# A gated recurrence on Trainium2: the candidate gate split into two tiles and one, and r's products moved ahead of z's

### What does this kernel compute?

```python
# x: (32, 14, 14, 384) f32; shown: what step the recurrence takes
seq = gn(x).reshape(32, 196, 384)
x_zrn = transpose(einsum("bnc,dc->bnd", seq, Wx) + bx, (1, 0, 2))   # Wx (1152, 384)

def step(h, xz):                        # h: (32, 384)
    h_zrn = h @ Wh.T + bh               # Wh (1152, 384)
    x_z, x_r, x_n = split(xz, 3)
    h_z, h_r, h_n = split(h_zrn, 3)
    z = sigmoid(x_z + h_z)
    r = sigmoid(x_r + h_r)
    ncand = tanh(x_n + r * h_n)
    h_new = (1 - z) * ncand + z * h
    return h_new, h_new

_, hs = scan(step, zeros((32, 384)), x_zrn)
x = x + einsum("bnc,dc->bnd", transpose(hs, (1, 0, 2)), Wp)
...
# second layer (depthwise convolution, selective scan in four directions, norm, gate): not touched
```

### What does the change do?

The sum of n and its tanh are taken in two pieces: tiles 0 and 1 (in n's bank) and tile 2, which now lies in r's bank behind the copies of r's tiles. z's last tile moves from r's bank to z's bank of the other set. The distance of the copies goes from 48 to 52 columns. On TensorE the low products of z's tiles 0 and 1 move behind r's high products, n's first low products leave out tile 2, and n's tile 2 comes after z's last tile, once r's sigmoid has read r's bank. On VectorE the scan of n's tile 2 stands ahead of the first scan of the new state. On ScalarE the sigmoid of z's last tile stands between the two tanh; bias and input of n are placed in two pieces.

```diff
--- before.py
+++ after.py
@@ -67,8 +67,8 @@
 W_TOP = 2.0 ** 14
 H_SCALE = 2.0 ** 15
 SUM_AT = 432
-Z_LAST_AT = 36
-COPY_PITCH = 48
+Z_LAST_AT = N_LAST_AT = 36
+COPY_PITCH = 52
 LOW_COPIES, HIGH_COPIES, LAST_COPIES = 6, 4, 8
 
 FIRST_TOKENS = 34
@@ -269,7 +269,7 @@
             "xproj_done", "xproj_used", "factors_ready", "biases_loaded", "bias_in", "x_placed",
             "rz_bias_ready", "z_diag_ready", "z_input_step", "z_input_done",
             "r_done", "z_done", "z_last_done", "n_done", "r_sum", "z_sum", "n_sum", "r_gate", "candidate",
-            "h_high_first", "h_new_first", "h_low_first", "z_last_gate", "h_high", "h_new", "h_low", "h_kept",
+            "n_first_done", "n_sum_first", "z_gate", "candidate_first", "h_high_first", "h_new_first", "h_low_first", "h_high", "h_new", "h_low", "h_kept",
 
             "yproj_ready", "x1_ready", "stats_ready", "gn_step", "g1_ready",
             "g2_ready", "counts_ready", "rstd_ready", "shift_ready", "xhat_even", "xhat_odd", "state_whole", "state_halves", "gate_done", "gate_kept", "pad_ready",
@@ -287,7 +287,8 @@
         def copies(t, gate, m, n):
 
             width = SLOT if gate == N_GATE else RZ_SLOT
-            return ps[:, 3 * (t % 2) + gate, 0:n * COPY_PITCH].rearrange("p (r c) -> p r c", r=n)[:, :, m * B * width:(m + 1) * B * width
+            bank, at = (R_GATE, N_LAST_AT) if (gate, m) == (N_GATE, Z_SUMMED) else (gate, m * B * width)
+            return ps[:, 3 * (t % 2) + bank, 0:n * COPY_PITCH].rearrange("p (r c) -> p r c", r=n)[:, :, at:at + B * width
                 ].rearrange("p r (b q) -> p r b q", q=width)
 
         def gate_slots(t, gate, at=0):
@@ -295,12 +296,16 @@
             width = SLOT if gate == N_GATE else RZ_SLOT
             return ps[:, 3 * (t % 2) + gate, at:at + SEQ * width].rearrange("p (c q) -> p c q", q=width)
 
+        def n_last_slots(t, at=0):
+
+            return ps[:, 3 * (t % 2) + R_GATE, at + N_LAST_AT:at + N_LAST_AT + B * SLOT].rearrange("p (c q) -> p c q", q=SLOT)
+
         def z_last_sums(t):
 
-            return ps[:, 3 * ((t + 1) % 2) + R_GATE, Z_LAST_AT:Z_LAST_AT + B]
+            return ps[:, 3 * ((t + 1) % 2) + Z_GATE, Z_LAST_AT:Z_LAST_AT + B]
 
         def z_last_copies(t, n):
-            return ps[:, 3 * ((t + 1) % 2) + R_GATE, 0:n * COPY_PITCH].rearrange("p (r c) -> p r c", r=n)[:, :, Z_LAST_AT:Z_LAST_AT + B]
+            return ps[:, 3 * ((t + 1) % 2) + Z_GATE, 0:n * COPY_PITCH].rearrange("p (r c) -> p r c", r=n)[:, :, Z_LAST_AT:Z_LAST_AT + B]
 
         def gate_sums(t, gate):
             return gate_slots(t, gate, SUM_AT)
@@ -843,17 +848,20 @@
                 dve.wait_ge(s["z_done"], t + 1)
                 summed(t, Z_GATE, rz_factors, s["z_sum"], Z_SUMMED * B)
 
+                dve.wait_ge(s["n_first_done"], t + 1)
+                dve.wait_ge(s["r_gate"], t + 1)
+                summed(t, N_GATE, n_factors, s["n_sum_first"], Z_SUMMED * B)
+
                 dve.wait_ge(s["n_done"], t + 1)
-                dve.wait_ge(s["r_gate"], t + 1)
-                summed(t, N_GATE, n_factors, s["n_sum"])
-
-                dve.wait_ge(s["candidate"], t + 1)
+                dve.tensor_tensor_scan(row(n_last_slots(t, SUM_AT)), row(n_factors[:, Z_LAST, :]), row(n_last_slots(t)), 0.0, ALU.mult, ALU.add
+                    ).then_inc(s["n_sum"], 1)
+
+                dve.wait_ge(s["candidate_first"], t + 1)
                 if t:
                     dve.wait_ge(s["h_kept"], 2 * t)
-                dve.wait_ge(s["z_last_done"], t + 1)
                 state(h_parts, FIRST_H).then_inc(s["h_high_first"], 1)
                 state(h_terms, FIRST_H).then_inc(s["h_new_first"], 1)
-                dve.wait_ge(s["z_last_gate"], t + 1)
+                dve.wait_ge(s["candidate"], t + 1)
                 state(h_parts, Z_LAST).then_inc(s["h_high"], 1)
                 state(h_terms, Z_LAST).then_inc(s["h_new"], 1)
                 dve.wait_ge(s["h_new_first"], t + 1)
@@ -1021,8 +1029,11 @@
             act.wait_ge(s["biases_loaded"], 32)
 
             for parity in range(2):
-                act.activation(gate_slots(parity, N_GATE)[:, :, S_BIAS].rearrange("p (k b) -> p k b", k=KC),
-                               bh_sb[:, N_GATE * KC:(N_GATE + 1) * KC].unsqueeze(2).broadcast_to([128, KC, B]), ACT.Copy
+                act.activation(gate_slots(parity, N_GATE)[:, FIRST_H, S_BIAS].rearrange("p (k b) -> p k b", k=Z_SUMMED),
+                               bh_sb[:, N_GATE * KC:N_GATE * KC + Z_SUMMED].unsqueeze(2).broadcast_to([128, Z_SUMMED, B]), ACT.Copy
+                               ).then_inc(s["bias_in"], 1)
+                act.activation(n_last_slots(parity)[:, :, S_BIAS],
+                               bh_sb[:, N_GATE * KC + Z_SUMMED:(N_GATE + 1) * KC].broadcast_to([128, B]), ACT.Copy
                                ).then_inc(s["bias_in"], 1)
             act.wait_ge(s["a_gn"], 9)
             act.activation(grstd[:, :], gsum[:, :], ACT.Ln).then_inc(s["a_rstd"], 1)
@@ -1075,7 +1086,8 @@
                 first = 3 * (t % 2)
                 act.activation(ps[:, first:first + 2, 0:SEQ * RZ_SLOT].rearrange("p g (c q) -> p g c q", q=RZ_SLOT)[:, :, :, RZ_X],
                                xg[:, R_GATE:Z_GATE + 1, t, :], ACT.Copy).then_inc(s["x_placed"], 1)
-                act.activation(gate_slots(t, N_GATE)[:, :, S_X], xg[:, N_GATE, t, :], ACT.Copy).then_inc(s["x_placed"], 1)
+                act.activation(gate_slots(t, N_GATE)[:, FIRST_H, S_X], xg[:, N_GATE, t, FIRST_H], ACT.Copy).then_inc(s["x_placed"], 1)
+                act.activation(n_last_slots(t)[:, :, S_X], xg[:, N_GATE, t, Z_LAST], ACT.Copy).then_inc(s["x_placed"], 1)
 
             act.wait_ge(s["rz_bias_ready"], 1)
             HIGH_AFTER = (4, 5, 7)
@@ -1095,12 +1107,13 @@
 
                 act.wait_ge(s["z_sum"], t + 1)
                 act.activation(h_factors[:, 0:Z_SUMMED * B, H_NEW], gate_sums(t, Z_GATE)[:, 0:Z_SUMMED * B, RZ_X], ACT.Sigmoid,
-                               scale=-1.0)
+                               scale=-1.0).then_inc(s["z_gate"], 1)
+                act.wait_ge(s["n_sum_first"], t + 1)
+                act.activation(h_terms[:, FIRST_H, H_CAND], gate_sums(t, N_GATE)[:, FIRST_H, S_X], ACT.Tanh).then_inc(s["candidate_first"], 1)
+                act.wait_ge(s["z_last_done"], t + 1)
+                act.activation(h_factors[:, Z_LAST, H_NEW], z_last_sums(t), ACT.Sigmoid, scale=minus_unscale[:, 0:1])
                 act.wait_ge(s["n_sum"], t + 1)
-                act.activation(h_terms[:, :, H_CAND], gate_sums(t, N_GATE)[:, :, S_X], ACT.Tanh).then_inc(s["candidate"], 1)
-                act.wait_ge(s["z_last_done"], t + 1)
-                act.activation(h_factors[:, Z_LAST, H_NEW], z_last_sums(t), ACT.Sigmoid, scale=minus_unscale[:, 0:1]
-                    ).then_inc(s["z_last_gate"], 1)
+                act.activation(h_terms[:, Z_LAST, H_CAND], n_last_slots(t, SUM_AT)[:, :, S_X], ACT.Tanh).then_inc(s["candidate"], 1)
                 if t + 2 < T:
 
                     act.wait_ge(s["z_input_done"], t + 2)
@@ -1442,7 +1455,7 @@
 
 
             pe.wait_ge(s["ident_ready"], 1)
-            pe.wait_ge(s["bias_in"], 2)
+            pe.wait_ge(s["bias_in"], 4)
 
             def largest_weight_row():
 
@@ -1534,33 +1547,36 @@
             pe.wait_ge(s["z_diag_ready"], 1)
             pe.wait_ge(s["w_low"], len(GATES))
             pe.wait_ge(s["factors_ready"], FACTOR_STEPS)
-            pe.wait_ge(s["x_placed"], 4)
+            pe.wait_ge(s["x_placed"], 6)
             z_last_input(0)
             for t in range(T):
 
                 if t:
                     pe.wait_ge(s["h_high_first"], t)
-                    pe.wait_ge(s["x_placed"], 2 * (t + 1))
-                weights_low(t, Z_GATE, range(Z_SUMMED), FIRST_TILES)
-                weights_low(t, N_GATE, range(KC), FIRST_TILES)
+                    pe.wait_ge(s["x_placed"], 3 * (t + 1))
+                weights_low(t, R_GATE, range(KC), FIRST_TILES)
+                weights_low(t, N_GATE, range(Z_SUMMED), FIRST_TILES)
                 if t:
                     pe.wait_ge(s["h_high"], t)
-                weights_low(t, R_GATE)
+                weights_low(t, R_GATE, range(KC), LAST_TILE)
                 if t:
                     pe.wait_ge(s["h_low_first"], t)
                 weights_high(t, R_GATE, None, range(KC), FIRST_TILES)
                 if t:
                     pe.wait_ge(s["h_low"], t)
                 weights_high(t, R_GATE, s["r_done"], range(KC), LAST_TILE)
-                weights_low(t, Z_GATE, range(Z_SUMMED), LAST_TILE)
+                weights_low(t, Z_GATE, range(Z_SUMMED))
                 weights_high(t, Z_GATE, s["z_done"], range(Z_SUMMED))
-                weights_low(t, N_GATE, range(KC), LAST_TILE)
-                weights_high(t, N_GATE, s["n_done"])
+                weights_low(t, N_GATE, range(Z_SUMMED), LAST_TILE)
+                weights_high(t, N_GATE, s["n_first_done"], range(Z_SUMMED))
                 if t + 2 <= T:
```

(7 more changed lines are left out.)

### What did one profiled run look like?

How to read it: one execution, slowest core, us unless ns; L and a number is a source line. 1 busy time by engine, 2 the same in 40 slices (tenths; PEclk the granted TensorE clock), 3 DMA queues, 4 the chain that set the end, 5 groups by cost and what they waited for, 6 DMA issues and landing times.

```text
span 790.8 us, 33311 instructions; the slowest of 8 cores (786.1 to 790.8 us)
## 1 busy us (share of the span) xinstructions
PE 667.9 (84%) x13702; PEld 549.3 (69%) x13702; DVE 567.7 (72%) x2190; ACT 436.3 (55%) x1798; POOL 390.0 (49%) x625
## 2 busy tenths in 40 slices
PE   1888888888888888888899989888887879887788
PEld 1788888888788887778877877646555457663556
DVE  6466555655556555655567765889999799999991
ACT  3555444444444444444443333777888678778672
POOL 5266532212221222212221220499999899999970
PEclk9999999999999999999999998999999899999999
DMA  8300000000000000000000000578556455755520
GB/s 248 95 5 4 4 5 4 4 5 4 4 4 5 5 4 4 5 4 4 5 4 4 4 5 2 136 155 197 176 164 167 164 124 170 186 143 163 123 72 31
DMA packets 10125, 51.53 MB, mean 65 GB/s; under 512 B 2324, under 2 KB 4468, under 8 KB 7028
## 3 DMA queue, kind: packets, MB, share of 16 engines
q1 hardware_dynamic: 9684, 49.39, 22.8%
q10 hardware_dynamic: 288, 0.01, 0.0%
HBM read 47.68 MB, written 1.71 MB: 62 GB/s over the span
## 4 chain that ended last, share of the span: by engine, by line
PE 31%; DVE 29%; ACT 15%; issue 11%; POOL 9%; DMA 4%; DVEq 0%; SPq 0%; POOLq 0%; ACTq 0%
PE ps L1484 16%; DVE ps L806 12%; DVE arena L970 10%; PE ps L1492 6%; POOL arena L600 6%; DVE h_parts L811 5%; ACT n_factors L1094 4%; ACT h_terms L1100 4%; ACT ps L1243 2%; DMA arena<-b_by_image 2%; PE ps L1528 2%; PE ps L1666 2%; DMA x_sb<-x_seq 1%; POOL arena L620 1%; DVE conv_out L928 1%
## 5 line engine op out<-in xcount | busy, mean ns | idle before, releaser
L1484 PE MATMUL ps<-h_parts,wh_parts 128*128 128x24 f16 x4704 | 213.9, 184 | 49.5 <-DVE h_parts L811 49.5
L1484 PEld LDWEIGHTS ps<-h_parts,wh_parts 128*128 128x128 f16 x4704 | 160.6, 96 | 87.2 <-DVE h_parts L811 87.2
L527 POOL TENSOR_SCALAR h_terms<-h_terms 128x12 f32<-128x12 f32 x196 | 49.6, 253 | 318.2 <-DVE h_terms L811 318.2
L970 DVE TENSOR_TENSOR_SCAN arena<-ps,arena 128x392 f32<-128x392 f32 (+1 forms) x133 | 172.9, 1324 | 4.6 <-POOL arena L600 3.4
L1492 PE MATMUL ps<-h_parts,wh_parts 128*128 128x32 f16 (+1 forms) x4704 | 171.2, 180 | 0.0
L1492 PEld LDWEIGHTS ps<-h_parts,wh_parts 128*128 128x128 f16 x4704 | 156.4, 96 | 0.0
L1666 PE MATMUL ps<-arena,ident 128*128 128x196 f32 (+1 forms) x512 | 148.7, 424 | 8.7 <-POOL arena L620 7.0
L1094 ACT ACTIVATE n_factors<-ps 128x12 f32<-128x12 f32 x196 | 37.8, 193 | 201.7 <-DVE ps L806 201.7
L806 DVE TENSOR_TENSOR_SCAN ps<-rz_factors,ps 128x36 f32<-128x36 f32 (+1 forms) x392 | 80.8, 225 | 91.3 <-PE ps L1492 90.6
L1666 PEld LDWEIGHTS ps<-arena,ident 128*128 128x128 f32 x512 | 86.8, 194 | 30.6 <-issue 8.7
L811 DVE TENSOR_TENSOR_SCAN h_parts<-h_factors,h_terms 128x24 f16<-128x24 f32 (+1 forms) x392 | 71.4, 182 | 49.7 <-ACT h_terms L1100 49.7
(11 more groups left out here) (250 smaller groups left out, 1110.3 us busy)
## 6 DMA issues: line engine op xcount, KB each, us to landing
wh_parts<-b_by_state SPq DMA_DIRECT2D x8, 1568.0 KB, 8.7
arena<-b_by_image SPq DMA_DIRECT2D x16, 784.0 KB, 10.7
wx_sb<-b_by_state SPq DMA_DIRECT2D x7, 1568.0 KB, 7.5
arena<-wh SPq DMA_DIRECT2D x3, 576.0 KB, 10.8
wx_sb<-wx SPq DMA_DIRECT2D x3, 576.0 KB, 13.3
x_sb<-x_seq SPq DMA_DIRECT2D x3, 392.0 KB, 6.6
z_input<-c_by_state SPq DMA_DIRECT2D x3, 392.0 KB
c_second<-c_by_state SPq DMA_DIRECT2D x3, 392.0 KB
```

What stands on the lines that cost most here:

```text
L970: return dve.tensor_tensor_scan(h, decay, h, 0.0, ALU.mult, ALU.add)
L1484: pe.matmul(copies(t, gate, m, LOW_COPIES)[:, :, :, S_HIGH], wh_parts[:, 1, gate, k, m * 128:(m + 1) * 128], h_parts[:, k * B:(k + 1) * B, ...
```

### How long did it take before?

| what | us |
|---|---|
| median of 3 runs (lowest, highest) | 792.47 (792.39, 792.51) |
| the profiled execution, its own time | 792.55 |
| its span on the slowest core (all cores 786.1 to 790.8) | 790.8 |
| TensorE matmuls busy over the span | 667.9 |
| VectorE busy over the span | 567.7 |
| ScalarE busy over the span | 436.3 |
| the stretch from 250 to 430 us, 180 us inside the recurrence: TensorE / VectorE / ScalarE / GpSimd busy | 160.45 / 109.92 / 77.97 / 40.49 |

### Did it help?

Faster: a run takes 2.3% less time than it did.

| | median us (lowest to highest) | profiled execution, its span |
|---|---|---|
| before | 792.49 (792.39 to 792.73) | 792.55, 790.8 |
| after | 774.55 (773.94 to 775.11) | 775.11, 773.4 |

The ratio is 0.977, 95% interval 0.9758 to 0.9781: 17.9 us less. The prediction said 762 us, range 753 to 778.

What follows compares the result with a forecast made beforehand. The prediction took the recurrence as bound: 0.19 us a step off the first loop gives 2.06, but a last-tile loop sets about 2.10, so 0.155 a step times 196 is 30 us less: 762 us, range 753 to 778.

Steps and rivals of the forecast that it cites:

- 0.15 us off ahead of r's end: TensorE ahead of r's end: 22 matmuls instead of 28, the six moved behind it taking 0.15 us off a step.
- 0.03 off n's shorter scan: VectorE's scan of n: 48 columns shrink to 32, saving say 0.03 us a step.
- under 0.01 off tanh: ScalarE's tanh of n: 8 columns instead of 12, saving under 0.01 us a step.
- the first tiles' loop: Recurrence's existing chain through r's scan, n's scan, tanh and state scan: 2.25 less 0.19, so 2.06 us.
- the last tile's loop: New loop from h's low part: matmuls 1.3, scan 0.2, tanh 0.2, state scans and low part 0.3, handovers 0.1; period near 2.10 us.
- all 196 steps gain the same: Whole recurrence: 0.155 us gained a step, times 196, is 30 us less.
- nothing outside it changes: Kernel outside the recurrence: no change expected there.
- The prediction's rule: TensorE ahead of r's end: each matmul moved behind it counted as 0.025 us, six as 0.15 us.
- The slower rival: Last tile's scan, extra sigmoid and third placement add 0.2 us to the loop: period 2.30, 802 us; chance of slower 0.05.

### Why was the prediction right, and what it had too large?

**The main cause.** A step of the recurrence (its period) takes 2.14 us instead of 2.25, and what sets the 2.14 is a new loop through the last tile: from h's low part of tiles 0 and 1 over r's high products and 35 more matmuls to n's tile 2, its scan, its tanh, the last state scans, and h's low part again. Three low products of n's tile 2 left out of this loop took the kernel from 774.55 to 763.43 us and the period from 2.14 to 2.07. Work of TensorE outside the loop, the input projection, moved into a wait of 0.1 us for z's sigmoid, changed nothing (775.35 us, period 2.14). Of the change itself, what pays is that r's sum has six matmuls fewer ahead of it and that n's scan of tiles 0 and 1 no longer waits for tile 2; the new loop keeps 0.07 us a step of that back.

**Direction and mechanism: right.** The prediction took 0.15 us off ahead of r's end, 0.03 off n's shorter scan (measured: 262 to 229 ns) and under 0.01 off tanh (187 to 183 ns). It expected the first tiles' loop (from the step's first matmul over r's scan and sigmoid, n's scan of tiles 0 and 1, tanh and the first state scan to the next step) at 2.06 us, and a second, longer one through the last tile to bind. Both are in the trace: the first tiles' loop holds 2.14 us with a stall of 0.08 in it, where r's high products wait for h's low part, and with the three products left out it ran at 2.07.

**The gain: too large, 30 us against 17.9.** Two terms were mis-sized, the last tile's loop and the number of steps that gain the full amount.

- The last tile's loop was put at 2.10 us and measures 2.14. Its matmuls were 1.27 us instead of 1.3 and its tanh 0.18 instead of 0.2, but the last state scan and the low part 0.33 instead of 0.3, and the handovers between engines 0.16 instead of 0.1 (0.04 into the scan, 0.03 into tanh, 0.03 into the state scan, 0.06 back to TensorE). The step's gain is 0.107 us (2.250 to 2.143) instead of 0.155, over 196 steps 9.4 us less.
- That all 196 steps gain the same was wrong by 4.1 us. In nine steps TensorE also makes the longest output projection (one f32 product of 392 columns, two records, 0.77 us in the chain of waits). The kernel before had room for most of it (period 2.27); after, the projection is still running when the new state is there: the weights of a step's first low product were loaded at 393.41 us, and the product started at 393.72, behind the projection. The period is 2.36 in these steps, so they lost time instead of gaining. With the other steps that hold such products the excess over the normal period is 2.7 us, against 0.2 before. And some steps are 0.12 or 0.29 us longer than the rest, each kind every 32 steps; together with some early ones this makes 2.5 us against 0.9 before.

The sum closes: 0.107 x 195 = 20.9, less 2.5 for the projections and 1.6 for the longer steps, is 16.8, and the recurrence went from 439.9 to 423.1, 16.8 us. That nothing outside it changes held as far as one trace of each kernel can tell: the other 1.1 us of the 17.9 is less than the 1.9 us by which the cores of the kernel before differ in when the recurrence begins (33.0 to 34.9 us).

In the lines below, the changed kernel's waits from 100 to 400 us, the slack that is left can be seen (us in total, times, longest): VectorE waited 88.2 us for TensorE's sums before and 49.4 after, and TensorE 35.8 us for the state before and 1.9 after (its weight loads 58.8 and 22.4).

```profile
...
DVE ps L811 <- PE ps L1505: 49.4, 141, 0.6
PEld ps L1497 <- DVE h_parts L816: 22.4, 132, 0.5
PE ps L1497 <- DVE h_parts L816: 1.9, 6, 0.4
...
```

**What the halves of the change are worth.** The reordering alone, with z's last tile moved to the other bank, took the kernel before to 783.6 us (8.9 us of the 17.9, or 9.5 against the 793.15 us that the kernel before took beside it): r is summed earlier, but n's one scan then waits for n's products, whose end stays 48 matmuls behind the step's start. The split with z's four low products kept ahead of r took it to 778.9. The whole change makes 774.55. The split without any of the reordering was not run. The prediction's rule that every matmul moved behind r's end is worth 0.025 us held for the loop that it looked at, and not for the kernel: four of the six were worth 4.4 us where the rule gives 20, as ahead of r three quarters of their time would have filled the stall of 0.08 us.

**The slower rival** of 802 us, in which the extra scan, the extra sigmoid and the third placement on ScalarE would fall into the loop, did not occur. VectorE's scan of tile 2 runs from 250.35, under ScalarE's tanh of tiles 0 and 1 (250.29 to 250.47), and the state scan follows at 250.51, 0.04 behind the tanh, much as elsewhere (0.03 from the last tanh to its state scan). z's last sigmoid (started at 250.37) overlaps both tanh, and the placements come behind the last tanh.

**Two notes on reading.** The chain of waits gave the whole step to TensorE, and this was the wrong hint: it follows overlapping matmuls whose ends are modelled, and when an engine's records touch it does not ask what the engine was waiting for. Here the input projection's record lasts until 250.80, past the next step's first matmul at 250.78, although the weight loads had stood idle for 0.15 us, waiting for the state scan. The Trainium skill, "Perfetto Trace Analysis", section "Summary: the profiler window per engine type", says that TensorE's reported end is an estimate; no run here measures that end itself, but VectorE's scan starts 0.04 us behind the modelled end of n's last product, so the true end is not later than that. And n's tile 2 lies in r's bank, so that TensorE can write it while VectorE scans n's bank: its products run from 250.02 to 250.31 and the scan from 250.03 to 250.26. The Trainium skill, "PSUM — Partial Sum Buffer", section "PSUM bank collisions raise a hardware error", says that two engines must not be at one bank in the same 32 partitions at once, whichever columns they touch. No run here shows such a collision; the order of the waits (tile 2's products behind r's sigmoid, z_last_input behind z's) is what that rule asks for.

### What carries over to other kernels?

When a change shortens the one loop of a recurrence, write down every other loop through the buffers it splits, each from a semaphore back to the same semaphore one step later, with each handover at its own measured length: the longest sets the period, and moving work out of one loop is worth only the distance to the next. A stall inside a loop is free room: look for the products that can be done with what has already come (two of the low products of n's tile 2, moved there, gave another 3 us, at 771.31 us). When an engine has little slack left, recount the steps that carry side work, for they no longer gain.

### What did the runs show of the hardware?

- A low or high product of 24 or 32 columns in f16 with its own weight load of 128 x 128 follows the one before it in 0.0255 us (41 from 249.04 to 250.09), though each lasts 0.18. The granted clock was 0.99 from 34 to 250 us and 1.00 from 250 to 430.
- VectorE starts one instruction late by 0.18 or 0.35 us at regular places, with nothing to wait for in the profile. The scans below follow each other by 0.12 us in a normal step of the changed kernel (187.99 to 188.11) and by 0.30 here:

```profile
...
187.99 0.21 DVE L816 TENSOR_TENSOR_SCAN h_parts<-h_factors,h_terms 128x24 f16<-128x24 f32 x1
188.11 0.18 DVE L816 TENSOR_TENSOR_SCAN h_terms<-h_factors,h_terms 128x24 f32<-128x24 f32 x1
...
190.13 0.21 DVE L816 TENSOR_TENSOR_SCAN h_parts<-h_factors,h_terms 128x24 f16<-128x24 f32 x1
190.43 0.21 DVE L816 TENSOR_TENSOR_SCAN h_terms<-h_factors,h_terms 128x24 f32<-128x24 f32 x1
...
```

  Such steps came at the same numbers on two cores (40, 72, 104, 136, each 0.12 us longer, and 19, 51, 83, 115, 147, each 0.29 longer, where n's scan is 0.35 late). The kernel before showed two longer steps in the same stretch, 0.10 and 0.35 us. In all of these, on both cores, a packet of 8 KB on the instruction queue q14 starts 0.6 to 1.0 us after the late instruction; other packets of that queue come without such a delay. This points to the loading of instructions, but by the times alone: no run was made on it, and the cause stays open.
